# Attention stage of a perceiver block: the row of work per tile written as eight steps of one shape instead of sixteen

## The chip, the cores and the metric

The kernel runs on one core of a Trainium2 chip. The metric is the device time of one execution in microseconds (us), the median of three runs.

## The reference, cut to what matters

Three sublayers follow each other on 4096 tokens (128 sequences of 32 queries) of width 256, each with a layer norm ahead of it and a residual sum behind it:

```python
x = x + xattn(layernorm(x), ctx_1024, ...)   # 16 heads of 16, each query row looks at 257 context rows
x = x + attn(layernorm(x), ...)              # causal linear attention over 32 tokens, phi = elu + 1
x = x + ffn(layernorm(x), ...)               # 8 experts, top 2, SiLU-gated, hidden width 512
```

In the cross attention, keys and values are projections of the context of each sequence (`x2 @ wk.T`, `x2 @ wv.T`), so every sequence costs its own projections, scores, softmax and value product. The linear attention is `q . cumsum(k v) / q . cumsum(k)`. The router takes `top_k(logits, 2)`.

## The kernel before

A tile is 128 tokens, four sequences (`b` = 0 to 3); there are 32 tiles (`TILES`). One loop runs over the tiles, and every engine has its own hand-written queue for it: the function `body(i)` in each engine's block. In round `i` three tiles are in work. Tile `i` is in the cross attention (`att`), tile `i-1` in the rest of cross attention and in the linear attention up to `attend` (`rest`), tile `i-2` in its end: merging of heads, the output projection WO2, the third layer norm, router logits, the choice of experts and the ranks (`late`). `nxt` is the work for tile `i+1`. Tensor engine (PE), vector engine (DVE), scalar engine (ACT) and GpSimd (POOL) hand over by semaphores alone, and each engine runs its own list strictly in the order in which it is written.

A round is cut into 16 units `u`, four per sequence (`g = u % 4`). Scores are made for a pair of two heads groups at once, so there are eight pairs `v` in a tile. On PE, by name:

- `scores` (line 1118): six matmuls for a pair, each on half of the array's rows. It waits for the exponentials of the pair before, since both use `score_ps`.
- `transpose_probs` (line 1130): four full transposes of the pair before into `bank4`. ACT copies them out (`copy_pt`, line 400).
- `values` (line 1145): the value product, 16 short matmuls on 32 columns of the array each.
- `project` (line 1099): six full matmuls for a part of the projections of the next sequence. Parts 0 and 1 are the two halves of the keys, parts 2 and 3 the values. They write `bank0` and `bank1` in turn; ACT rounds the keys to a high part (`copy_proj`, line 389) and DVE makes the remainder (`keys_remainder`, line 732).
- the tile-level groups: `numerators_back` (line 1198), the transposes of `merged`, `xn2`, `xn3` and `xn1` (line 1072), WO2 (line 1247), `expand` (line 1256), WO1 (line 1266), the router logits (line 1271), the q and k projection of the linear attention (line 1281) and its v projection (line 1288), ranks (line 1297), `query` (line 1155), `batch_scores` (line 1175), `attend` (line 1185).

On DVE: `negative_max` (line 725) takes the maximum over the scores, on which the exponentials of ACT wait; `fold_o` (740, 743) empties the value product; `choose` (802 to 819) copies the logits out of `bank7` and picks the experts; `rank` (842 to 855), `weigh` (826 to 837), `mask_scores` (878).

On POOL: `split_heads` (581) makes the masked queries of a sequence, `ctx_remainder` (587), `stat_rows` (627) makes the rows that `expand` needs, `rstd` (560, 563) the inverse deviation of a norm, and two indirect DMAs (669) per tile write the 128 normalised rows, with their weights in two more columns, to the place of each expert. These wait for `rows_ready`, the last step of `weigh`.

Of the kernel before, what the change touches and what calls it, by code (L numbers as in the profile page):

```python
# [6 lines left out]
B, NQ, D = 128, 32, 256  # L7
# [40 lines left out]
def perceiver(nc, x, ctx_t, tail_t, w_attn, w_kv, bias_rows, bias_qk, wg, w_expert,  # L48
# [10 lines left out]
    with ExitStack() as stack:  # L59
# [305 lines left out]
        def _(act):  # L365
# [93 lines left out]
            def body(i):  # L459
                att, nxt, rest, late = phases(i)  # L460
                for u in range(UNITS):
                    b, g = u // G, u % G

                    if late and u == 3:
# [3 lines left out]
                    if late and u == 6:  # L468
                        copy_xt(i - 2, 2, xn3_t, f_ps)
                    if rest and u == 8:  # L470
                        copy_xt(i - 1, 1, xn2_t, c_ps)
                    if nxt and u == 11:
                        copy_xt(i + 1, 0, xn1_t, f_ps)
                    if nxt and u == 13:
                        copy_q(i + 1)
                    if att and u >= 2 and u % 2 == 0:
                        copy_pt(i, u // 2 - 1)
                    if rest and u == 0:
                        copy_pt(i - 1, PAIRS - 1)
                    if att and u % 2 == 0:  # L480
                        exponentials(i, u // 2)
                    if late and u == 6:

                        nc.scalar.copy(xn3[:, 1, 0:D], xn3[:, 0, 0:D]).then_inc(twin_out, 1)
                    if att and u == 4:
# [3 lines left out]
                    if late and u == 8:  # L489
# [4 lines left out]
                    if att and g == 3:  # L494
                        last_column(i, b)
                    if att and g != 2 and b < 3:
                        copy_proj(i, b + 1, min(g, 2))
                    elif att and g != 2 and nxt:
                        copy_proj(i + 1, 0, min(g, 2))
                    if att and g == 0 and (b < 2 or nxt):  # L500

                        round_ctx(i + b // 2, (b + 2) % BT)
                    if rest and u == 15:
                        act.wait_ge(av_done, i)
                        if not (isinstance(i, int) and i < 2):
                            act.wait_ge(nt_done, i - 1)
                        nc.scalar.copy(num_t[:], c_ps[:].rearrange("p (k n) -> p k n", k=G)).then_inc(num_out, 1)
                    if rest and u == 9:
                        act.wait_ge(qkb_out, i)
                        nc.scalar.activation(qk_min[:], qk_min[:], ACT.Exp).then_inc(qke_out, 1)  # L510
# [34 lines left out]
        def _(pool):  # L545
# [55 lines left out]
            def body(i):  # L601
                att, nxt, rest, late = phases(i)
                for u in range(UNITS):
                    b, g = u // G, u % G
                    if isinstance(i, int) and i == TILES and u == 3:
# [6 lines left out]
                    if isinstance(i, int) and i == TILES + 1 and u == 0:  # L612
# [5 lines left out]
                    if rest and u == 0:  # L618
# [10 lines left out]
                    if att and g == 1 and b < 3:  # L629
                        split_heads(i, b + 1)  # L630
                    if nxt and u == 15:
                        split_heads(i + 1, 0)
                    if rest and u == 2:
# [3 lines left out]
                    if nxt and u == 3:  # L637
                        rstd(i + 1, 0)
                    if late and u == 4:
                        rstd(i - 2, 2)  # L640
                    if isinstance(i, int) and i == TILES + 1 and u == 4:
# [3 lines left out]
                    if rest and u == 6:  # L645
                        rstd(i - 1, 1)
                    if att and u == 7:
# [4 lines left out]
                    if rest and u == 10:  # L652
# [4 lines left out]
                    if rest and u == 12:  # L657
# [4 lines left out]
                    if late and u == 12:  # L662
# [9 lines left out]
                    if att and g == 1 and (b < 2 or nxt):  # L672
                        ctx_remainder(i + b // 2, (b + 2) % BT)
# [35 lines left out]
        def _(dve):  # L709
# [79 lines left out]
            def add_x2(t):  # L789
# [6 lines left out]
                dve.wait_ge(x2_out, t + 1)  # L796
                norm_stats(t, 2, x2[:])
# [59 lines left out]
            def biases(t):  # L857
# [3 lines left out]
                if not first(t):  # L861
                    dve.wait_ge(av_done, t)
                nc.vector.tensor_tensor(v_aug[:, :, 0:HD], f_ps[:, 0:D].rearrange("p (h d) -> p h d", h=H),
                                        bias_sb[:, 1].rearrange("p (h d) -> p h d", h=H), ALU.add)\
                    .then_inc(v2_out, 1)
                dve.wait_ge(qk_done, t + 1)
# [14 lines left out]
            def body(i):  # L881
                att, nxt, rest, late = phases(i)
                for u in range(UNITS):
                    b, g = u // G, u % G
                    if att and u % 2 == 0:
                        negative_max(i, u // 2)
                    if rest and u == 0:
# [6 lines left out]
                    if att and u >= 3 and (u - 3) % G == 3:  # L894
                        fold_o(i, (u - 3) // G)
                    if rest and u == 2:
                        fold_o(i - 1, BT - 1)

                    if late and u == 5:
# [545 lines left out]
```

## Time and profile before

| what | value |
|---|---|
| time, median of 3 runs | 1621.44 us (1620.6 to 1622.63) |
| the profiled execution's own time | 1616.53 us |
| its span, first to last instruction | 1614.7 us |
| PE busy | 1516.0 us, 94% of the span |
| DVE, ACT, POOL busy | 64%, 53%, 51% |
| granted TensorE clock, mean | 0.982 of 2.4 GHz |
| attention rounds | up to about 1191 us, 37.1 us each |
| from there to the first expert matmul | about 63 us |
| 71 expert tiles | the rest |

A busy share counts a matmul from its start to its modelled end, and ends overlap with the next start. So the distance from one start to the next tells what a matmul costs, not its duration. Times of rows are counted from the start of the span.

### The profile page before, as it was taken

Reading aid. Unit: us, or ns where it says so; the run is one execution under the profiler, and the core shown is the slowest. Engines: PE = TensorE matmul, PEld = TensorE weight load, DVE = VectorE, ACT = ScalarE, POOL = GpSimd, SP = SyncE. Lnnn points to the kernel's source line nnn. Section 1 sums busy time; section 2 is a strip of 40 time slices with the busy share of each in tenths; the row PEclk is TensorE's granted clock in tenths of the full one; section 3 lists DMA queues with packets and bytes.
Section 4 is the critical chain, followed back from the end, with each engine's and each line's share of the span. In section 5 each row is a group of like instructions: output and inputs, shape, how many; then the busy total and the mean of one; then the engine's idle time right before and its main releaser. Section 6 shows DMA issues by size and latency. Waiting matters only on the chain.

```text
span 1614.7 us, 49877 instructions
## 1 busy us (share of the span) xinstructions
PE 1516.0 (94%) x15962; PEld 1268.6 (79%) x15963; DVE 1026.0 (64%) x2621; ACT 863.6 (53%) x2489; POOL 827.0 (51%) x991
## 2 busy tenths in 40 slices
PE   6999999999999999999999999999972899999997
PEld 5788788788888888887888888887851788888886
DVE  3566666766767666667667666666665456556554
ACT  5666666666666666666666666665630232233222
POOL 4556555655556566556555565565532233333333
PEclk9999999999999999999999999999995999999999
DMA  4222222222212222212222122212147233333332
GB/s 147 70 64 63 68 65 62 78 66 67 67 62 68 78 62 62 71 62 72 72 62 72 62 68 72 68 62 72 59 141 233 58 52 52 59 52 53 56 55 39
DMA packets 89517, 115.89 MB, mean 72 GB/s; under 512 B 9616, under 2 KB 74640, under 8 KB 89360
## 3 DMA queue, kind: packets, MB, share of 16 engines
q1 hardware_dynamic: 70240, 84.78, 17.5%
q0 software_dynamic: 17520, 30.35, 9.1%
q10 hardware_dynamic: 1728, 0.37, 0.1%
q8 instruction: 18, 0.29, 0.1%
q14 instruction: 11, 0.09, 0.0%
HBM read 79.61 MB, written 35.86 MB: 72 GB/s over the span
## 4 chain that ended last, share of the span: by engine, by line
PE 61%; DVE 14%; DMA 10%; issue 9%; ACT 4%; POOL 1%; SPq 1%; POOLq 0%; ACTq 0%; DVEq 0%
PE bank L1099 16%; PE bank L1130 7%; PE score_ps L1118 7%; PE bank L1343 6%; DMA out<-ye,to_row 4%; DMA out<-padding,to_row 4%; DVE xn L720 4%; PE bank L1145 3%; PE bank L1281 3%; PE bank L1362 3%; PE bank L1175 2%; PE bank L1155 2%; PE bank L1185 2%; PE bank L1256 2%; PE bank L1247 2%
## 5 line engine op out<-in xcount | busy, mean ns | idle before, releaser
L400 ACT COPY prob_t<-bank 128x512 f32<-128x512 f32 x256 | 150.3, 587 | 215.1 <-PE bank L1130 211.6
L432 ACT ACTIVATE prob<-score_ps,neg_max 128x257 f32<-128x257 f32 x512 | 239.2, 475 | 26.0 <-DVE neg_max L725 21.8
L587 POOL TENSOR_TENSOR ctx_lo<-ctx_sb,ctx_hi 128x516 fp32r<-128x516 f32 x128 | 167.5, 1309 | 159.7 <-ACT ctx_hi L381 159.1
L725 DVE TENSOR_REDUCE neg_max<-score_ps 128x2 f32<-128x514 f32 x256 | 176.3, 689 | 84.8 <-PE score_ps L1118 84.8
L732 DVE TENSOR_TENSOR k_lo<-bank,k_hi 128x258 fp32r<-128x258 f32 x256 | 107.8, 421 | 125.1 <-ACT k_hi L389 125.1
L1130 PE MATMUL bank<-ident_sb,prob 128*128 128x128 f32 x1024 | 168.2, 287 | 0.0
L525 ACT CAST hid_hi<-score_ps 128x512 fp32r<-128x512 f32 x71 | 41.6, 586 | 206.7 <-PE score_ps L1350 206.7
L389 ACT CAST k_hi<-bank 128x258 fp32r<-128x258 f32 x256 | 97.2, 380 | 91.5 <-PE bank L1099 89.4
L1130 PEld LDWEIGHTS bank<-ident_sb,prob 128*128 128x128 f32 x1024 | 107.8, 141 | 35.3 <-ACT prob L432 0.2
L1025 DVE TENSOR_TENSOR hid_lo<-score_ps,hid_hi 128x512 fp32r<-128x512 f32 x71 | 49.1, 692 | 126.3 <-ACT hid_hi L525 126.3
L1099 PE MATMUL bank<-kv_hi,ctx_hi 128*128 128x256 f32 x512 | 126.4, 328 | 1.5 <-DVE k_lo L732 1.5
L1099 PE MATMUL bank<-ctx_hi,kv_hi 128*128 128x258 f32 x512 | 127.8, 331 | 0.0
L1145 PE MATMUL bank<-prob_t,v_sb 128*32 128x64 f32 x4096 | 109.5, 224 | 18.4 <-DVE o_t L743 18.0
L268 POOL TENSOR_TENSOR phi_heads<-qk_phi,fold_mask_sb 128x512 f32<-128x512 f32 x32 | 47.1, 1472 | 148.7 <-DVE qk_phi L924 148.7
L1145 PEld LDWEIGHTS bank<-prob_t,v_sb 128*32 128x32 f32 x4096 | 73.3, 109 | 60.4 <-issue 52.5
L694 POOL DMA_INDIRECT out<-ye,to_row x36 | 56.3, 1565 | 121.5 <-DVE ye L1033 86.3
L391 ACT COPY v_sb<-bank 128x512 f32<-128x512 f32 x128 | 75.0, 586 | 79.7 <-PE bank L1099 79.7
L694 POOL DMA_INDIRECT out<-padding,to_row x35 | 54.7, 1564 | 107.5 <-DVE padding L1033 87.5
L627 POOL TENSOR_TENSOR stat_rows<-inv_stat,query_eye_sb 128x1024 f32<-128x1024 f32 x32 | 61.2, 1913 | 84.2 <-DVE inv_stat L893 75.5
L1099 PE MATMUL bank<-ctx_hi,kv_lo 128*128 128x258 f32 x512 | 103.4, 283 | 0.0
L1099 PE MATMUL bank<-ctx_lo,kv_hi 128*128 128x258 f32 x512 | 103.2, 283 | 0.0
L432 ACT ACTIVATION_READ_ACCUMULATOR prob<-score_ps,neg_max 128x1 f32 x512 | 103.1, 201 | 0.0
(170 smaller groups left out, 4237.5 us busy)
## 6 DMA issues: line engine op xcount, KB each, us to landing
ctx_sb<-ctx_t SPq DMA_DIRECT2D x128, 257.0 KB, 3.1
piece_sb<-w_expert SPq DMA_DIRECT2D x32, 384.0 KB, 3.3
w_rest<-piece_sb SPq DMA_DIRECT2D x32, 384.0 KB, 2.3
expert_lo<-w_rest POOLq DMA_DIRECT2D x8, 1536.0 KB, 11.0
xe<-routed SPq DMA_DIRECT2D x71, 129.0 KB
x_ln<-x SPq DMA_DIRECT2D x32, 128.0 KB, 2.4
x_res<-x SPq DMA_DIRECT2D x32, 128.0 KB, 2.7
out<-x SPq DMA_DIRECT2D x32, 128.0 KB, 1.7
```

The source lines that it names most:

```text
L389: nc.scalar.copy(k_hi[:, b % 2, k], bank_of[:, 0:M_EVEN]).then_inc(proj_out, 1)
L400: nc.scalar.copy(prob_t[:, v % 2], pt_ps[:].rearrange("p (g m n) -> p g m n", g=2, m=2))\
L432: nc.scalar.activation(prob[:, g], score_ps[:, half, 0:M], ACT.Exp, bias=neg_max[:, 2 * v + half:2 * v + half + 1], scale=1.0, accum_out=r ...
L587: nc.gpsimd.tensor_tensor(ctx_lo[:, b % 2], ctx_sb[:], ctx_hi[:, b % 2].bitcast(f32), ALU.subtract).then_inc(ctx_lo_out, 1)
L694: pool.indirect_dma_start(out.rearrange("t p d -> (t p) d"), bass.IndirectOffsetOnAxis(ap=to_row[k][:], axis=0), ye[k], None, compute_op=A ...
L725: nc.vector.tensor_reduce(neg_max[:, 2 * v:2 * v + 2], score_ps[:, :, 0:M], AX, ALU.max, negate=True)\
L732: nc.vector.tensor_tensor(k_lo[:, b % 2, k], proj_ps[(b * 3 + k) % 2][:, 0:M_EVEN], k_hi[:, b % 2, k].bitcast(f32), ALU.subtract).then_inc ...
L1099: last = mm(to, held, moved, start=(s == 0), stop=(s == len(steps) - 1))
L1118: last = mm(score_ps[:, half, 0:M_EVEN], q, (k_hi, k_lo)[x][rows, b % 2, c], start=(s == 0), stop=(s == len(PASSES) - 1))
L1130: last = tr(pt_ps[:, k * P:(k + 1) * P], prob[:, v % 2 * 2 + half, m * P:(m + 1) * P], ident_sb[:])
L1145: last = mm(o_ps[32 * q:32 * q + 32, c * 2 * NQ:(c + 1) * 2 * NQ], v_sb[:, b % 2, m, c * P + 32 * q:c * P + 32 * q + 32], prob_t[:, v % 2, ...
L1343: last = mm(dst[:], (xe_hi, xe_lo)[x][:, d], weights[w][:, d], start=(s == 0), stop=(s == len(steps) - 1))
```

## The change

The 16 units become 8 steps `p`, one per pair. In every step PE does, in this order: `scores(p)`, `values(p-2)`, `transpose_probs(p-1)`, the tile-level groups of the step, and then two parts of the projections at once (twelve matmuls). So the value product is issued one pair later than before and ahead of the transposes; both parts of the keys stand in the first step of a sequence, both parts of the values in the second. The other engines get lists of the same eight steps. Beside the regrouping:

- `v` of the linear attention is written to `bank6` (`c_ps`) and no longer to `bank7`; its projection comes after the bias of q and k has been added (`qkb_step`), its own bias (`bias_v`) after `choose`.
- `expand` stands ahead of WO2; the q and k projection stands in step 4, ahead of the transposes of `xn3`, and the logits, the v projection and the transposes of `xn1` stand in step 5.
- ACT does the exponentials of a pair ahead of the copy of the transposes.
- On POOL the two indirect DMAs move behind `split_heads` and `ctx_remainder`, to the very end of a round, and `stat_rows` moves behind the first `split_heads` of a round.

```diff
-                for u in range(UNITS):
-                    b, g = u // G, u % G
-                    if att and u % 2 == 0:
-                        scores(i, u // 2)
-                    if att and u >= 2 and u % 2 == 0:
-                        transpose_probs(i, u // 2 - 1)
...
-                    if att and u >= 3 and u % 2 == 1:
-                        values(i, u // 2 - 1)
...
-                    if att:
-                        if b < 3:
-                            project(i, b + 1, g)
...
+                for p in range(PAIRS):
+                    b, c = p // C, p % C
+                    if att:
+                        scores(i, p)
+                    if att and p >= 2:
+                        values(i, p - 2)
+                    if rest and p < 2:
+                        values(t, PAIRS - 2 + p)
+                    if att and p >= 1:
+                        transpose_probs(i, p - 1)
...
+                    if nxt and p == 5:
+                        pe.wait_ge(ln_out[0], i + 2)
...
                         if late:
                             pe.wait_ge(lg_step, 5 * r + 1)
...
+                    if att and (b < 3 or nxt):
+                        for part in (2 * c, 2 * c + 1):
+                            project(i + (b + 1) // BT, (b + 1) % BT, part)
```

The rows below are the built programs' own order, of one round; `x2` and the like are repeats, and the shape is that of the output. First PE in the last units of a round before:

```order
L1118 MATMUL score_ps<-k_hi,heads_hi 128x258 x2
L1118 MATMUL score_ps<-k_lo,heads_hi 128x258 x2
L1118 MATMUL score_ps<-k_hi,heads_lo 128x258 x2
L1130 MATMUL bank<-ident_sb,prob 128x128 x4
L1099 MATMUL bank<-kv_hi,ctx_hi 128x256 x2
L1099 MATMUL bank<-kv_lo,ctx_hi 128x256 x2
L1099 MATMUL bank<-kv_hi,ctx_lo 128x256 x2
L1185 MATMUL bank<-a_t,v_aug 32x128 x16
L1145 MATMUL bank<-prob_t,v_sb 32x64 x8
L1099 MATMUL bank<-kv_hi,ctx_hi 128x256 x2
L1099 MATMUL bank<-kv_lo,ctx_hi 128x256 x2
L1099 MATMUL bank<-kv_hi,ctx_lo 128x256 x2
```

The same place, step 7, now:

```order
L1129 MATMUL score_ps<-k_hi,heads_hi 128x258 x2
L1129 MATMUL score_ps<-k_lo,heads_hi 128x258 x2
L1129 MATMUL score_ps<-k_hi,heads_lo 128x258 x2
L1156 MATMUL bank<-prob_t,v_sb 32x64 x8
L1141 MATMUL bank<-ident_sb,prob 128x128 x4
L1196 MATMUL bank<-a_t,v_aug 32x128 x16
L1110 MATMUL bank<-kv_hi,ctx_hi 128x256 x2
L1110 MATMUL bank<-kv_lo,ctx_hi 128x256 x2
L1110 MATMUL bank<-kv_hi,ctx_lo 128x256 x2
L1110 MATMUL bank<-kv_hi,ctx_hi 128x256 x2
L1110 MATMUL bank<-kv_lo,ctx_hi 128x256 x2
L1110 MATMUL bank<-kv_hi,ctx_lo 128x256 x2
```

The value product no longer stands between two blocks of projections but between scores and transposes, and `attend` stands between transposes and projections. Next POOL from the split of `phi` to the end of a round and over into the next round, before:

```order
L268 TENSOR_TENSOR phi_heads<-qk_phi,fold_mask_sb 128x512
L661 TENSOR_TENSOR x<-x,bias_sb 128x256
L669 DMA routed<-xn,slot 33920x258 x2
L587 TENSOR_TENSOR ctx_lo<-ctx_sb,ctx_hi 128x516
L572 TENSOR_TENSOR q_lo<-q_t,q_hi 128x256
L581 TENSOR_TENSOR heads_hi<-q_hi,scaled_mask_sb 128x256
L581 TENSOR_TENSOR heads_lo<-q_lo,scaled_mask_sb 128x256
...
L627 TENSOR_TENSOR stat_rows<-inv_stat,query_eye_sb 128x1024
```

And now:

```order
L268 TENSOR_TENSOR phi_heads<-qk_phi,fold_mask_sb 128x512
L666 TENSOR_TENSOR x<-x,bias_sb 128x256
L575 TENSOR_TENSOR q_lo<-q_t,q_hi 128x256
...
L590 TENSOR_TENSOR ctx_lo<-ctx_sb,ctx_hi 128x516
L674 DMA routed<-xn,slot 33920x258 x2
...
L584 TENSOR_TENSOR heads_hi<-q_hi,scaled_mask_sb 128x256
L584 TENSOR_TENSOR heads_lo<-q_lo,scaled_mask_sb 128x256
...
L636 TENSOR_TENSOR stat_rows<-inv_stat,query_eye_sb 128x1024
```

The indirect DMAs and one more `split_heads` now stand directly ahead of `stat_rows`. Last, DVE around the copy of the logits, on which the transposes of `xn1` wait, before:

```order
L740 TENSOR_SCALAR o_even<-bank,parity_sb 128x64
L743 SCALAR_TENSOR_TENSOR o_t<-bank,parity_sb,o_even 128x2x32
...
L732 TENSOR_TENSOR k_lo<-bank,k_hi 128x258
L720 TENSOR_SCALAR xn<-x,ln 128x256
L802 COPY logits<-bank 128x8
```

And now, in step 5:

```order
L728 TENSOR_REDUCE neg_max<-score_ps 128x2
...
L735 TENSOR_TENSOR k_lo<-bank,k_hi 128x258
...
L735 TENSOR_TENSOR k_lo<-bank,k_hi 128x258
...
L743 TENSOR_SCALAR o_even<-bank,parity_sb 128x64
L746 SCALAR_TENSOR_TENSOR o_t<-bank,parity_sb,o_even 128x2x32
L944 SCALAR_TENSOR_TENSOR qk_phi<-qk_phi,qk_min 128x512
L803 COPY logits<-bank 128x8
```

Five operations, the maximum of the step included, and the phi operation now stand between the step's scores and the copy of the logits, which belong to the same step as the logits' matmuls.

## Rows read from the trace of the kernel before

**Rows 1.** Stretches of the span: busy time of each engine, granted clock, DMA.

```profile
50.00:1165.00 1115.00, 1084.45 (x12982) 899.79 (x12981) 758.09 (x1991) 709.44 (x2134) 649.75 (x780) 1.00 0.22 67
```

**Rows 2.** Timeline of PE, one pair: start, us, line, operation, repeats, idle before.

```profile
303.72 0.40 PE L1099 MATMUL bank<-kv_hi,ctx_lo 128*128 128x256 f32 x2
304.05 0.39 PE L1118 MATMUL score_ps<-k_hi,heads_hi 64*128 64x258 f32 x2
...
304.61 0.66 PE L1130 MATMUL bank<-ident_sb,prob 128*128 128x128 f32 x4
305.02 0.49 PE L1099 MATMUL bank<-ctx_hi,kv_hi 128*128 128x258 f32 x2
305.34 0.40 PE L1099 MATMUL bank<-ctx_hi,kv_lo 128*128 128x258 f32 x2
305.58 0.41 PE L1099 MATMUL bank<-ctx_lo,kv_hi 128*128 128x258 f32 x2
```

**Rows 3.** Timeline of PE, a value product between two blocks of projections.

```profile
314.38 0.40 PE L1099 MATMUL bank<-ctx_lo,kv_hi 128*128 128x258 f32 x2
314.74 0.43 PE L1145 MATMUL bank<-prob_t,v_sb 128*32 128x64 f32 x16
315.10 0.51 PE L1099 MATMUL bank<-ctx_hi,kv_hi 128*128 128x258 f32 x2
315.44 0.40 PE L1099 MATMUL bank<-ctx_hi,kv_lo 128*128 128x258 f32 x2
```

**Rows 4.** Timeline of PE, the v projection, batch scores, attend, the next round's scores.

```profile
325.57 1.03 PE L1288 MATMUL bank<-w_sb,xn_t 128*128 128x256 f32 x4
...
333.64 0.64 PE L1175 MATMUL bank<-phi_heads,qk_phi 64*32 64x128 f32 x16
...
339.01 1.08 PE L1185 MATMUL bank<-a_t,v_aug 128*32 128x128 f32 x32
...
341.14 0.39 PE L1118 MATMUL score_ps<-k_hi,heads_hi 64*128 64x258 f32 x2
```

**Rows 5.** Waits in 300 to 600 us (eight rounds): us, times, longest.

```profile
PE bank L1145 <- DVE o_t L743: 4.3, 16, 0.3
PE bank L1072 <- DVE xn L720: 3.6, 8, 0.5
```

**Rows 6.** Timeline of POOL: stat_rows, one part of split_heads, the indirect DMAs.

```profile
305.80 1.92 POOL L627 TENSOR_TENSOR stat_rows<-inv_stat,query_eye_sb 128x1024 f32<-128x1024 f32 x1 [2.65 <-DVE inv_stat L893]
...
308.25 0.61 POOL L581 TENSOR_TENSOR heads_lo<-q_lo,scaled_mask_sb 128x256 fp32r<-128x256 f32 x1
...
334.56 1.07 POOL L669 DMA_INDIRECT routed<-xn,slot  x1 [0.95 <-DVE xn L837]
335.94 0.97 POOL L669 DMA_INDIRECT routed<-xn,slot  x1 [0.30 <-issue]
```

**Rows 7.** Timeline of DVE: maximum, fold_o, keys_remainder, weigh, mask_scores.

```profile
304.72 0.69 DVE L725 TENSOR_REDUCE neg_max<-score_ps 128x2 f32<-128x514 f32 x1 [2.08 <-PE score_ps L1118]
...
308.95 0.27 DVE L740 TENSOR_SCALAR o_even<-bank,parity_sb 128x64 f32<-128x64 f32 x1
309.26 0.28 DVE L743 SCALAR_TENSOR_TENSOR o_t<-bank,parity_sb,o_even 128x64 f32<-128x64 f32 x1
309.46 0.42 DVE L732 TENSOR_TENSOR k_lo<-bank,k_hi 128x258 fp32r<-128x258 f32 x1
...
331.93 0.15 DVE L826 TENSOR_SCALAR exp_gap<-exp_gap 128x1 f32<-128x1 f32 x1
...
333.07 0.57 DVE L837 COPY xn<-pair_weight 128x2 f32<-128x2 f32 x1
...
336.01 2.29 DVE L878 TENSOR_TENSOR a_t<-bank,causal_sb 128x2048 f32<-128x2048 f32 x1
```

**Rows 8.** Two lines of weigh: ns min/median/max, first and last start.

```profile
L830 DVE COPY xn<-token_no x32: 150/744/746, 109.6 to 1234.6; 128x2 f32<-128x2 f32 x32
L837 DVE COPY xn<-pair_weight x32: 170/567/595, 110.5 to 1234.9; 128x2 f32<-128x2 f32 x32
```

More of the change, by code:

```diff
@@ L493, in body @@
                         nc.scalar.activation(exp_gap[:, 0:1], exp_gap[:, 0:1], ACT.Exp).then_inc(gap_exp, 1)
[L494 to L510, printed above, removed]
+                    if nxt and p == 6:
+                        copy_q(i + 1)
             iterations(act, body)
@@ L904, in body @@
[L904 to L910 removed]
+                    if rest and p == 3:
+                        norm_scale(i - 1, 1, x1[:], xn2[:])
+                    if more and c == 1:
+                        keys_remainder(t_next, b_next, 0)
+                        keys_remainder(t_next, b_next, 1)
@@ L1258, in body @@
                                           start=True, stop=True)
                         last.then_inc(ex_done, 1)
-                    if late and u == 5:
+                    if late and p == 2:
+                        pe.wait_ge(mt_out, r + 1)
+                        for c2 in range(C):
+                            last = mm(f_ps[:, 0:D], merged_t[:, c2], w_sb[:, WO2, c2], start=(c2 == 0),
+                                      stop=(c2 == C - 1))
+                        last.then_inc(wo2_done, 1)
@@ new lines, in body @@
+                    if rest and p == 2:
+                        pe.wait_ge(norm_out, t + 1)
+                        for c2 in range(C):
+                            last = mm(c_ps[:, 0:D], o_tail[:, c2], w_sb[:, WO1, c2], start=(c2 == 0),
+                                      stop=(c2 == C - 1))
+                        last.then_inc(wo1_done, 1)
+                    if rest and p == 3:
+                        pe.wait_ge(ln_out[1], t + 1)
+                        transposed(c_ps, xn2, xt_done[1])
@@ new lines, in body @@
+                    if rest and p == 4:
+                        pe.wait_ge(xt_out[1], t + 1)
+                        for k in range(4):
+                            w, c2 = (WQ2, WK2)[k // C], k % C
+                            for d in range(C):
+                                last = mm(c_ps[:, k * P:(k + 1) * P], w_sb[:, w, d, c2 * P:(c2 + 1) * P], xn2_t[:, d],
+                                          start=(d == 0), stop=(d == C - 1))
+                        last.then_inc(qk_done, 1)
+                    if late and p == 4:
@@ L1261, in body @@
                         pe.wait_ge(ln_out[2], r + 1)
                         transposed(f_ps, xn3[:, 0], xt_done[2])
-                    if rest and u == 5:
-                        pe.wait_ge(norm_out, t + 1)
-                        for c in range(C):
-                            last = mm(c_ps[:, 0:D], o_tail[:, c], w_sb[:, WO1, c], start=(c == 0), stop=(c == C - 1))
-                        last.then_inc(wo1_done, 1)
-                    if late and u == 6:
+                    if late and p == 5:
```

272 lines of the change are left out of this document (135 added, 137 removed).

## The prediction

> **What bounds the kernel now.** I read the stretches first. Between 50 and 1165 us PE is busy for 1084 of 1115 us, at the full granted clock of 2.4 GHz [rows 1], so in the attention rounds, three quarters of the time, PE is the engine to watch. One round lasts 341.14 - 304.05 = 37.1 us [rows 2, 4]. Then the waits: per round PE stands about 0.54 us before value products (DVE's `fold_o` is late) and 0.45 us before the transposes of a norm [rows 5], 0.98 us in all. The rest, 36.1 us, looks busy, but not all of it is work, which the PE timeline shows by the distance from one start to the next. Two projection matmuls in a stream take 0.24 us (305.34 to 305.58). From the last two projections to the scores it is 0.33, and the second pair of projections after a block of another kind comes 0.32 to 0.35 us after the first [rows 2, 3]. The array changes there between full matmuls, halves of rows (scores) and 32-column pieces (value product). Each such change costs PE 0.1 to 0.2 us in which nothing flows.
>
> **The change: switches.** Per pair, before, with the distances between starts: last projections to scores 0.33, scores 0.56, transposes 0.41, first projections 0.32, then 0.24 [rows 2]; to the value product 0.36 (0.33 where nothing is waited for), value product 0.36, first projections 0.34, then 0.24 [rows 3]. Sum 3.14 us. Now: to scores 0.33, scores 0.56, value product 0.36, transposes 0.41, first projections 0.32 and four more pairs at 0.24: 2.94 us. So 0.20 us less per pair, 1.6 us per round. I take the change from scores to value product to cost what the one from scores to transposes costs, and that from value product to transposes what it costs into projections; neither pair of neighbours occurs before. Bounds: each could be free (0.1 us better per pair) or cost 0.1 more, 0.8 us per round either way.
>
> Some of it is given back. Before, `expand`, the batch scores and `attend` were followed by another tiled block (scores or a value product), which had to be entered anyway. Now each is followed by projections. Leaving a tiled block for full matmuls costs about 0.2 us (0.1 ahead of the first, 0.1 ahead of the second pair [rows 3]), and `attend` also has to be entered from the transposes, 0.1 more: 0.2 + 0.2 + 0.33 = 0.73 us. Net 0.87 us less per round.
>
> The Trainium skill ("TensorEngine Tiling (Array Packing)", Key Properties) says that changing the tiling mode drains TensorE, in whatever direction. The trace agrees as to the fact, with 0.33 where 0.24 would do. A flat price per change would count the changes alone: 36 per round before (four per pair and four around the tile-level groups), 32 now; at the 0.2 us that leaving a tiled block costs, 0.8 us saved in place of 0.87. I keep the sum by rows.
>
> **The change: the old waits.** The value product is now two steps behind, so `fold_o` has a whole step more; the place of the norm wait moves too. I take off all 0.98 us and look for what is late next. Without stalls the round is 37.1 - 0.98 - 0.87 = 35.25 us. Of this 8 x 2.94 are the bare steps; the tile-level groups take the rest, 11.7 us.
>
> **What is late next.** I walked each engine through a round, with durations of the rows. Three places come out.
>
> *Expand, step 1.* `expand` waits for `stat_rows`, and on POOL the indirect DMAs and a `split_heads` now stand ahead of it. The chain starts in step 6. The batch scores begin 2.05 us into it (bare part 1.41 us up to the end of the transposes, ranks 0.4, four small matmuls at the transposes' pace of 0.41 for four, a short wait for the phi split of DVE), `mask_scores` starts 2.37 us later (333.64 to 336.01) and takes 2.29 us [rows 4, 7]: it ends 6.7 us into a step of about 5.85 us. DVE then does in step 7 the maximum (0.69), two `keys_remainder` (0.42 each), `fold_o` (0.51) and `weigh`. An operation that doesn't depend on the one before starts 0.08 us before its end (309.46 against 309.26 + 0.28) [rows 7]. That puts the start of `weigh` at 2.6 us of step 7. `weigh` took 1.7 us (331.93 to 333.64), but two of its copies took 0.74 and 0.57 where they can take 0.15 and 0.17 [rows 7, 8]; POOL is idle now at this point, so I take 0.8 us: `rows_ready` at 3.4. Then 0.95 until the first DMA is issued, 1.07, 0.30, 0.97 [rows 6] bring POOL to 6.7; `split_heads` 2 x 0.61 to 7.9; `stat_rows` 1.92 to 9.85 us. PE reaches `expand` after step 7 (2.94 + `attend` 0.9 + its exchange 0.33 = 4.18), step 0 (2.94 + 0.44), 1.41 and two transposes, 0.22: 9.2 us. New stall: 0.7 us. Bounds: with the first 0.95 hidden nothing is left; with `weigh` at its old length 1.5 us.
>
> *Transposes of `xn1`, step 5.* They go into `bank7`, from which DVE must first have copied the logits of the same step. DVE's list after the step's scores: maximum from 0.67 us after their start [rows 2, 7], two `keys_remainder`, `fold_o`, the phi operation (512 elements, about as long as the maximum), the copy 0.15: 3.25 us into the step. PE is there at 1.41 + logits 0.42 (four again) + v projection 0.86 (1.03 less its overlapping end [rows 4]) = 2.7. Stall 0.6 us; bounds 0.3 (phi earlier) and 0.9 (no overlaps on DVE).
>
> *Transposes of `xn2`, step 3.* The chain x1, statistics, POOL's `rstd`, `norm_scale` still lies between WO1 and them, with about one step between, and `norm_scale` also stands behind the step's maximum: ready 1.75 us into the step, PE is there at 1.41, and its projections then wait 0.1 for the key remainder behind. I take 0.5, about what the old wait was [rows 5]; bounds 0 and 1.1 (held by POOL as `weigh`'s copies were).
>
> Sum 1.8 us. 35.25 + 1.8 = 37.05 us: the round comes out as before within 0.1 us. This holds for the 28 rounds that have all four kinds of work. The first three lack some of the new stalls and gain 1.6, 1.2 and 0.7 us. Behind the last round everything is a chain: the v projection (1.03 us) leaves the way to phi, `expand` no longer waits for WO2 and the ranks are no longer ahead of phi; `choose` gets in between phi and its split. I put 3 us of gain there, between 0 and 5. The clock and the expert stage are not touched.
>
> Together 28 x 0.05 + 3.5 + 3 = 8 us less. The profiled execution took 1616.5 us (its span 1614.7), the median of the runs is 4.9 above; so 1609 for such an execution and 1621.4 - 8 = 1614 us (rounded up) for the median.
>
> **Rivals.**
> 1. *Stalls balance gain*, as above: 1614, own range 1600 to 1628. Chance 0.4. For it: each chain is read from rows. Against: three numbers of half a microsecond each have to come out.
> 2. *The chains are short enough.* If POOL prepares the first DMA while it waits (0.95 us) the expand stall is gone: 28 x 0.7 = 20 us more gain, 1594 us. For it: the 0.95 is called a wait for DVE's last copy in the rows [rows 6], and could in part be the copy's own ending. Against: it is on the row after the copy had ended (334.56 against 333.64). If the norm wait vanishes also, 1580. Chance 0.25.
> 3. *POOL sets the pace at `expand`* (the other side). Every 0.1 us that `rows_ready` comes later than 3.4 us into step 7 is 0.1 us per round. `weigh` at its old 1.7 us makes the stall 1.6: 28 x 0.9 = 25 us more, 1639. It is slower than before from 3.7 us on. For it: `weigh` is last in DVE's list behind `mask_scores`, and its copies were slow in nearly all rounds (median 744 and 567 ns [rows 8]). Against: POOL has nothing to do just then. Chance 0.3.
> 4. *The new neighbours save nothing*: changes from scores to value product and on to transposes cost as much as those removed, 0.1 more each: 28 x 1.6 lost of the gain, up to 1655. Chance 0.05; against it, the cost into transposes is the smallest that rows 2 show.
>
> The page "SBUF — State Buffer" of the Trainium skill (SBUF: two separate sides) holds that DVE and GpSimd share a port pair as an exclusive lock. That is rival 3's way to lateness should `ctx_remainder` still run when `weigh` begins; in my walk it is through about a third of a microsecond before, and if it isn't, the time is rival 3's.
>
> **How the numbers follow.** 0.2% (3.2 us) is about what a measurement of this kernel can tell from no change. Faster than that is below 1618.2: rival 1 lies there in six cases of ten, rival 2 wholly: 0.24 + 0.25, 0.49. Within: 0.18 of rival 1 and a little of 3, 0.10. Slower: the rest of 1, nearly all of 3, and 4: 0.41. The range takes rival 2's first form and rival 3 whole: 1590 to 1643.
>
> **What the profile after would show.** Right: projections in a row of six pairs at 0.24 us; value product between scores and transposes, 2.9 to 3.0 us for a bare step; no wait of a value product for `o_t`; new PE waits before `expand` (for POOL's `stat_rows`) near 0.7, before `xn1` near 0.6 and before `xn2` near 0.4 us; a round of 37.0. Wrong: a round at 36 or less means that a stall was hidden, most likely that of `expand`; above 37.6, that one is larger, or that scores now wait for exponentials, which need 0.67 + 0.69 us and then ACT's two activations out of the 2.94 us there are.

## The result, and the profile after

| what | before | after |
|---|---|---|
| median | 1621.53 us (1620.6 to 1622.63, 4 runs) | 1603.76 us (1602.45 to 1604.71, 4 runs) |
| the profiled execution's own time / span | 1616.53 / 1614.7 us | 1604.24 / 1602.4 us |
| one round, mean of rounds 4 to 30 | 37.10 us | 36.55 us |
| last pair's scores to first expert matmul | 66.9 us | 70.9 us |

The ratio is 0.989 (0.9878 to 0.9903): 17.8 us faster, where 7.5 were forecast. The first two steps of a round after, on PE (start, us, line, operation, repeats, idle before), answer to [rows 2, 3]:

```profile
301.28 0.39 PE L1129 MATMUL score_ps<-k_hi,heads_hi 64*128 64x258 f32 x2
...
301.84 0.43 PE L1156 MATMUL bank<-prob_t,v_sb 128*32 128x64 f32 x16
302.20 0.66 PE L1141 MATMUL bank<-ident_sb,prob 128*128 128x128 f32 x4
302.70 0.60 PE L1208 MATMUL bank<-ident_sb,qk_min 128*128 128x128 f32 x4
303.05 0.48 PE L1110 MATMUL bank<-ctx_hi,kv_hi 128*128 128x258 f32 x2
303.38 0.40 PE L1110 MATMUL bank<-ctx_hi,kv_lo 128*128 128x258 f32 x2
...
304.67 0.39 PE L1129 MATMUL score_ps<-k_hi,heads_hi 64*128 64x258 f32 x2
...
306.80 1.08 PE L1255 MATMUL bank<-stat_rows,expand_sb 128*64 128x256 f32 x8 [0.35 <-POOL stat_rows L636]
```

Step 0 is the bare step and four transposes: 304.67 - 301.28 = 3.39 us. It takes 0.56 us to the value product, 0.36 from there to the transposes, and 0.24 between projections in a row. 2.94 + 0.44 = 3.38 was the forecast. The busy time answers to [rows 1]: PE has work in 1068 of 1100 us, still at the full granted clock, so it is still the engine to watch.

```profile
50.00:1150.00 1100.00, 1068.38 (x13000) 898.46 (x12998) 758.88 (x1993) 716.85 (x2140) 635.37 (x781) 1.00 0.22 68
```

The last step of the round, with `attend`, and the next round's scores answer to [rows 4]:

```profile
334.65 0.66 PE L1141 MATMUL bank<-ident_sb,prob 128*128 128x128 f32 x4
335.24 1.08 PE L1196 MATMUL bank<-a_t,v_aug 128*32 128x128 f32 x32
336.25 0.51 PE L1110 MATMUL bank<-kv_hi,ctx_hi 128*128 128x256 f32 x2
...
337.86 0.39 PE L1129 MATMUL score_ps<-k_hi,heads_hi 64*128 64x258 f32 x2
```

The round is 337.86 - 301.28 = 36.58 us. The waits of PE in 300 to 600 us (us in total, times, longest) answer to [rows 5]; none is for `o_t` any more:

```profile
PE bank L1255 <- POOL stat_rows L636: 3.1, 9, 0.3
PE bank L1083 <- DVE logits L803: 3.1, 8, 0.4
PE bank L1083 <- DVE xn L723: 1.3, 8, 0.2
```

The three places are those that were named. At two of them, `expand` and `xn1`, the idle time in the view is less than what the place costs, as the experiments show. POOL at the end of a round answers to [rows 6]:

```profile
334.41 1.29 POOL L590 TENSOR_TENSOR ctx_lo<-ctx_sb,ctx_hi 128x516 fp32r<-128x516 f32 x1
337.88 1.07 POOL L674 DMA_INDIRECT routed<-xn,slot  x1 [2.19 <-DVE xn L838]
339.26 0.97 POOL L674 DMA_INDIRECT routed<-xn,slot  x1 [0.30 <-issue]
340.25 0.63 POOL L584 TENSOR_TENSOR heads_hi<-q_hi,scaled_mask_sb 128x256 fp32r<-128x256 f32 x1
...
341.39 1.92 POOL L636 TENSOR_TENSOR stat_rows<-inv_stat,query_eye_sb 128x1024 f32<-128x1024 f32 x1
```

And DVE in that stretch answers to [rows 7], and one of the two copies of `weigh` over all rounds (ns min/median/max) to [rows 8]; the other took 168 to 171 ns:

```profile
332.24 2.29 DVE L882 TENSOR_TENSOR a_t<-bank,causal_sb 128x2048 f32<-128x2048 f32 x1 [1.61 <-PE bank L1186]
...
336.22 0.14 DVE L827 TENSOR_SCALAR exp_gap<-exp_gap 128x1 f32<-128x1 f32 x1
...
336.79 0.17 DVE L838 COPY xn<-pair_weight 128x2 f32<-128x2 f32 x1
```

```profile
L831 DVE COPY xn<-token_no x32: 148/149/150, 116.8 to 1220.8; 128x2 f32<-128x2 f32 x32
```

Step 7 begins at 333.74. `weigh` begins 2.48 us into it (walked in the prediction: 2.6) and is done at 336.96, which is 3.2 us into it (walked: 3.4). The copies are short in every round, for POOL's `ctx_remainder` has ended at 335.70. The first DMA begins 0.92 us after the end of the last copy, as before (334.56 after 333.64 [rows 6, 7]). `stat_rows` ends at 343.31, `expand` begins at 343.36, 9.62 us after the start of step 7 (walked: 9.85).

### The profile page after: what moved, and what is told of

Read it like the earlier page. It is cut to its first block, busy times and chain, and to the rows that moved or that the text cites. A ratio compares the mean times of both kernels' runs of the same rounds, so it can differ in the third digit from the quotient of the medians.

```text
span 1602.4 us, 49908 instructions
## 1 busy us (share of the span) xinstructions
PE 1501.9 (94%) x15962; PEld 1269.8 (79%) x15963; DVE 1023.6 (64%) x2621; ACT 868.7 (54%) x2489; POOL 809.8 (51%) x991
## 4 chain that ended last, share of the span: by engine, by line
PE 63%; issue 12%; DVE 10%; POOL 7%; DMA 4%; ACT 1%; POOLq 1%; SPq 0%; DVEq 0%; ACTq 0%
PE bank L1110 16%; PE bank L1355 10%; PE score_ps L1129 6%; PE bank L1374 5%; PE bank L1141 4%; PE bank L1279 4%; POOL stat_rows L636 4%; DVE k_lo L735 3%; PE bank L1186 3%; PE bank L1156 2%; PE bank L1083 2%; PE bank L1255 2%; PE bank L1166 2%; PE bank L1262 2%; DMA out<-padding,to_row 2%
## 5 line engine op out<-in xcount | busy, mean ns | idle before, releaser
L389 ACT CAST k_hi<-bank 128x258 fp32r<-128x258 f32 x256 | 93.0, 381 | 58.5 <-PE bank L1110 57.3
L1110 PE MATMUL bank<-kv_hi,ctx_hi 128*128 128x256 f32 x512 | 115.6, 307 | 4.2 <-DVE k_lo L735 4.2
L1110 PE MATMUL bank<-ctx_hi,kv_hi 128*128 128x258 f32 x512 | 118.2, 312 | 0.0
L674 POOL DMA_INDIRECT routed<-xn,slot x64 | 65.8, 1028 | 96.3 <-DVE xn L838 84.2
L882 DVE TENSOR_TENSOR a_t<-bank,causal_sb 128x2048 f32<-128x2048 f32 x32 | 73.3, 2291 | 51.6 <-PE bank L1186 51.6
L1110 PE MATMUL bank<-kv_lo,ctx_hi 128*128 128x256 f32 x512 | 102.8, 282 | 0.0
L1110 PE MATMUL bank<-kv_hi,ctx_lo 128*128 128x256 f32 x512 | 102.3, 281 | 0.0
```

Source lines behind the costliest of these rows:

```text
L389: nc.scalar.copy(k_hi[:, b % 2, k], bank_of[:, 0:M_EVEN]).then_inc(proj_out, 1)
L1110: last = mm(to, held, moved, start=(s == 0), stop=(s == len(steps) - 1))
```

## The experiments

Each edit was made in the kernel after, unless it is said otherwise. The ratios are to the kernel before as it ran beside each experiment: 1621.3 us beside the first four (`expand`, `xn1`, both, the order of the switches), 1620.1 beside the others. The steps are distances between the starts of scores, means of rounds 4 to 30. In the kernel after, steps 0 to 7 are 3.38, 4.76, 4.67, 3.68, 4.95, 5.06, 5.92 and 4.12 us.

**The stall at `expand`.** `stat_rows` goes ahead of the first `split_heads` of a round.

```diff
-                    if att and c == 0 and b < 3:
-                        split_heads(i, b + 1)
...
                     if rest and p == 0:
                         pool.wait_ge(last_copied, i * BT)
...
+                    if att and c == 0 and b < 3:
+                        split_heads(i, b + 1)
```

> The changed kernel (rounds of 36.55 us) with one exchange on POOL: stat_rows stands ahead of the first split_heads of a round. Theory 1: PE's stall before expand (0.43 us per round) is POOL's list, in which the two indirect DMAs and a split_heads of 1.2 us stand ahead of stat_rows. Then step 1 falls from 4.76 to about 4.35 us, the round to 36.1, and the time by 28 x 0.42 and about 1 us behind the last round, to 1591 us. Rival: what expand really waits for is something else of the same moment (the merged heads of DVE, the copy of num_t), or the gain turns into a longer stall in step 3 or 5: no change within 2 us of the changed kernel's 1603.8.

1591.68 us (1588.87 to 1592.84), ratio to before 0.9813 (0.98 to 0.9826). Round 36.15, step 1 4.36; the others stay within 0.01. Waits of PE in 300 to 600 us, all of them:

```profile
PE bank L1083 <- DVE logits L803: 3.0, 8, 0.4
PE bank L1083 <- DVE xn L723: 1.3, 8, 0.2
```

So `expand` cost 0.40 us a round: 28 x 0.40 = 11.2 of the 12.1 us by which the medians differ. The gain of about 1 us behind the last round, also expected, did not come: there `expand` still begins 9.4 us after the last scores, as the indirect DMAs alone still stand ahead of `stat_rows`.

**The stall at `xn1`.** The copy of the logits is taken out of `choose` and goes ahead of `fold_o` and of the phi operation.

```diff
-            def choose(r):
+            def copy_logits(r):
                 dve.wait_ge(lg_done, r + 1)
                 nc.vector.tensor_copy(logits[:], f_ps[:, 0:E]).then_inc(lg_step, 1)
...
+                    if late and p == 5:
+                        copy_logits(i - 2)
                     if att and c == 1 and b > 0:
                         fold_o(i, b - 1)
```

> The changed kernel with one exchange on DVE: the copy of the logits in step 5 stands right behind the two keys_remainder, ahead of fold_o and of the phi operation. Theory 1: PE's stall before the transposes of xn1 (0.55 us per round) is this copy coming too late. Then step 5 falls from 5.06 to about 4.5 us, the round to 36.0, the time by 28 x 0.55 = 15 us to 1588 us. Rival: phi, which now comes about 0.2 us later on DVE, delays the phi split and with it the batch scores in step 6, and part of the gain goes there: 1592 to 1598 us.

1601.62 us (1599.28 to 1601.77), 0.9874 (0.9859 to 0.9889). Step 5 fell from 5.06 to 4.46, so the stall was worth 0.60; step 6 rose from 5.92 to 6.45. The gain is smaller than theory and rival had it, though the place at which the rival put the loss is right. First the new wait of PE in 300 to 600 us, then PE and DVE over the place:

```profile
PE bank L1190 <- issue: 5.3, 8, 0.7
```

```profile
327.78 0.51 PE L1314 MATMUL bank<-chosen_any,tri_sb 128*128 128x8 f32 x4
328.96 0.64 PE L1190 MATMUL bank<-phi_heads,qk_phi 64*32 64x128 f32 x16 [0.67 <-issue]
```

```profile
323.88 0.17 DVE L802 COPY logits<-bank 128x8 f32<-128x8 f32 x1
...
324.50 0.68 DVE L948 SCALAR_TENSOR_TENSOR qk_phi<-qk_phi,qk_min 128x512 f32<-128x512 f32 x1
...
327.24 0.42 DVE L866 TENSOR_TENSOR v_aug<-bank,bias_sb 128x256 f32<-128x256 f32 x1
327.57 0.68 DVE L728 TENSOR_REDUCE neg_max<-score_ps 128x2 f32<-128x514 f32 x1
328.18 0.68 DVE L268 TENSOR_TENSOR phi_heads<-qk_phi,fold_mask_sb 128x512 f32<-128x512 f32 x1
```

PE comes 0.6 us sooner, but DVE runs with hardly a gap from the logits over `choose` and `bias_v` to the phi split (328.18 + 0.68 = 328.86), for which the batch scores wait. The view calls that wait "issue"; the end of the split just ahead of 328.96 gives it away. Over steps 5 and 6 DVE's list set the pace, and 0.52 of 0.60 us was given back one step later: the kernel after already stood within 0.08 us a round of DVE's pace here.

**Both.**

> Both exchanges at once. Theory 1: the two stalls have separate causes, and the gains add: round 35.6 us, 1576 us. Rival: PE gets ahead of DVE or POOL elsewhere (mask_scores to weigh to the indirect DMAs, the xn2 norm), so that the second gain is worth less than half of what it is alone: 1583 us or more.

1591.42 us (1588.63 to 1592.79), 0.981 (0.9797 to 0.9824), round 36.07: step 1 4.36, step 5 4.45, step 6 6.45. That is the rival's outcome, and by a wide margin: the two edits add up (0.40 and 0.08 us a round), but the second is worth almost nothing.

**The phi split ahead of `choose`**, on top of both.

```diff
+                    if rest and p == 5:
+                        split_phi(nc.vector, 0).then_inc(phi0_out, 1)
                     if late and p == 5:
                         choose(i - 2)
...
-                    if rest and p == 6:
-                        split_phi(nc.vector, 0).then_inc(phi0_out, 1)
```

> The kernel with both exchanges (stat_rows first, logits copied first; rounds of 36.07 us) and DVE's phi split moved from behind the maximum of step 6 to right behind the phi operation in step 5, ahead of choose. Theory 2: once the copy of the logits is early, PE waits at the batch scores of step 6 (step 6 grew from 5.92 to 6.45 us) because the whole DVE list of step 5, then the maximum and the phi split lie ahead of them; without maximum and split in that chain the batch scores are free when bias_v is done. Step 6 falls to about 5.8, the round to 35.4, the time to 1573 us. Rival: what holds them is choose and bias_v, or POOL's part of phi: step 6 stays above 6.2, 1585 us or more.

1572.93 us (1571.8 to 1574.28), 0.9706 (0.969 to 0.9722). Round 35.55: step 5 stays at 4.46, step 6 is back at 5.92. PE at that place, and DVE:

```profile
322.03 0.61 PE L1314 MATMUL bank<-chosen_any,tri_sb 128*128 128x8 f32 x4
322.57 0.64 PE L1190 MATMUL bank<-phi_heads,qk_phi 64*32 64x128 f32 x16
```

```profile
319.46 0.69 DVE L268 TENSOR_TENSOR phi_heads<-qk_phi,fold_mask_sb 128x512 f32<-128x512 f32 x1
```

DVE's part of the split is done at 320.15, 2.4 us before PE wants it. So it was DVE's split that the batch scores had waited for, late because of what stood ahead of it in the list. The round is 0.52 us shorter, 14.6 us over 28 rounds, and the last pair starts 16.8 us sooner. The medians differ by 18.5, of which about 1 us may be the machine, since the kernel before was 1.2 us faster beside this run. All of it for one operation that moved up in a list.

**`attend` beside the value product.** On top of it, `attend` of step 7 goes ahead of the transposes, so that two groups of 32 columns stand side by side.

```diff
                         values(t, PAIRS - 2 + p)
+                    if rest and p == 7:
+                        attend(t)
                     if att and p >= 1:
                         transpose_probs(i, p - 1)
...
-                    if rest and p == 7:
-                        attend(t)
```

> The kernel of the run with the early phi split, and on PE attend moved from behind the transposes of step 7 to right behind the value product, which has the same tiling. Theory 1 (price by kind of exchange): two changes of tiling fewer per round, step 7 falls from 4.12 to about 3.8 us, the round by 0.33, 9 us in all below the other run; only if mask_scores is done by then (it ends about 0.8 us into the step, attend would start at 0.8). Rival: attend waits for mask_scores and nothing is gained, or less than 3 us.

1566.3 us (1564.86 to 1568.23), 0.967 (0.9654 to 0.9686), the fastest version: 6.6 us less, where 9 were expected. Step 7 fell from 4.12 to 3.86:

```profile
324.61 0.43 PE L1160 MATMUL bank<-prob_t,v_sb 128*32 128x64 f32 x16
324.89 1.08 PE L1200 MATMUL bank<-a_t,v_aug 128*32 128x128 f32 x32
```

`attend` begins 0.28 us after the value product, where transposes, which are full matmuls, begin 0.36 after it.

**The stall at `xn2`.** On top of that, the scaling of the second norm goes ahead of the maximum of step 3.

```diff
+                    if rest and p == 3:
+                        norm_scale(i - 1, 1, x1[:], xn2[:])
                     if att:
                         negative_max(i, p)
...
-                    if rest and p == 3:
-                        norm_scale(i - 1, 1, x1[:], xn2[:])
```

> The kernel of the run with attend moved, and on DVE the norm of xn2 ahead of the maximum of step 3. Theory 1: the stall before the xn2 transposes (about 0.3 us, step 3 at 3.68 us) is DVE's maximum ahead of the norm; step 3 falls to about 3.4 us, 28 x 0.3 = 8 us less than the run before. Rival: the inverse deviation from POOL is ready only about 1 us into the step, so the maximum, the exponentials and then the scores of step 4 come later, and PE waits there instead: step 3 at 3.6 us or more, no gain.

1577.74 us (1576.89 to 1579.13), 0.9737 (0.9721 to 0.9753): slower by 11.4 us. Step 3 rose from 3.68 to 4.05, and PE waits there for another:

```profile
PE bank L1114 <- DVE k_lo L735: 4.5, 9, 0.5
```

The wait for `xn` is gone, and the key remainders, behind both in DVE's list, now hold the projections. The rival's outcome came, though at another place than the scores of step 4. The new order only changed what PE waits for, and for longer.

**The order of the switches.** In the kernel after, the value product goes behind the transposes and nothing else changes.

```diff
                     if att:
                         scores(i, p)
+                    if att and p >= 1:
+                        transpose_probs(i, p - 1)
...
                     if att and p >= 2:
                         values(i, p - 2)
...
-                    if att and p >= 1:
-                        transpose_probs(i, p - 1)
```

> The changed kernel with the value product behind the transposes of the step instead of between scores and transposes, nothing else moved. Theory 1, price by kind of exchange: four changes of the array's tiling per pair again in place of three, 0.20 us more per pair, 1.6 per round, less 0.33 where attend now follows the value product in its own mode, and less what the three stalls (expand, xn2, xn1) shrink when PE comes 0.2 us later: steps 0, 2, 4 longer by 0.2 each, step 7 shorter by 0.1, rounds of 37.3 to 37.8, 1623 to 1639 us. Rival: the gain of the change came from the longer rows of projections and the waits taken away, not from the neighbourhood of value product and scores: rounds within 0.2 us of 36.55, 1600 to 1609 us.

1616.24 us (1614.69 to 1618.23), 0.9967 (0.9955 to 0.998): 12.5 us over the kernel after. The round is 36.95 us. Steps 3.53, 4.75, 4.87, 3.68, 5.15, 5.06, 5.92 and 3.99. The steps 0, 2, 4 and 7 did what was expected of them, but both ranges for the round and the time were missed: the result lies between theory and rival. Step 0, from which a price can be read:

```profile
304.81 0.66 PE L1141 MATMUL bank<-ident_sb,prob 128*128 128x128 f32 x4
305.40 0.43 PE L1156 MATMUL bank<-prob_t,v_sb 128*32 128x64 f32 x16
305.76 0.66 PE L1208 MATMUL bank<-ident_sb,qk_min 128*128 128x128 f32 x4
```

From the transposes to the value product it is 0.59 us, where it was 0.50 to the next transposes (302.20 to 302.70). This order has one change of the array's tile size more in every step but the last. In the kernel after PE goes from full matmuls (128*128) to scores (64*128), to the value product (128*32) and back to full: three changes. Here the transposes, which are full, stand between scores and value product: four. Over a round the rows have 38 changes here, 32 in the kernel after, 36 before and 30 with `attend` beside the value product. Steps 0, 2 and 4, with one change more each, are 0.15 to 0.20 longer. Steps 1, 3, 5 and 6 have one more too and are no longer: there another engine sets the time, and the change hides in a wait; those for `stat_rows` and for the logits fell from 3.1 us to 1.4 and 1.5 in 300 to 600 us. In step 7 the value product stands beside `attend`, which makes one change less, and the step is 0.13 shorter. With `attend` moved it was two changes less and 0.26 shorter.

**The value product alone**, in the kernel of before.

```diff
                         scores(i, u // 2)
+                    if att and u >= 4 and u % 2 == 0:
+                        values(i, u // 2 - 2)
+                    if rest and u in (0, 2):
+                        values(t, PAIRS - 2 + u // 2)
...
-                    if att and u >= 3 and u % 2 == 1:
-                        values(i, u // 2 - 1)
-                    if rest and u == 1:
-                        values(t, PAIRS - 1)
```

> The kernel before with the move of the value product alone: in every even unit the order is scores, value product of two pairs back, transposes; the odd units keep projections and tile-level groups. All lists of the other engines as before. Theory 1 (price by kind of exchange): 37.10 - 1.56 for the exchanges - 0.54 for the waits on fold_o + 0.2 and 0.33 where batch scores and attend are now followed by projections = 35.5 us per round if nothing else is late; the norm waits that stand in units 5, 7 and 10 take part of it back, up to 0.8 us: 35.5 to 36.3, 1571 to 1596 us. Rival: the gain of the change came from the regrouping into eight steps and twelve projections in a row: rounds of 36.8 or more, 1612 us or more.

1638.23 us (1632.6 to 1639.7), 1.0107 (1.0089 to 1.0126): slower, where the theory had 1571 to 1596. The time lies in the rival's range, but the waits below, and not the length of a row of projections, make it so. Steps 0 to 7 of the kernel before, counted from scores to scores, are 3.58, 5.22, 4.40, 4.76, 6.14, 3.62, 5.37 and 3.99 us; here they are 3.38, 5.50, 4.41, 5.04, 6.06 (7.55 in some rounds), 3.23, 5.36 and 4.28. Steps 0 and 5 show the gain of 0.2 and more; in step 5 a wait for `o_t` has gone too. In step 1 WO2 now waits for the copy of `merged_t` on ACT. In step 7 `attend` lost the tiled block behind it, which makes one change more, and the next scores come 0.46 us after the last projections in place of 0.32; the two are 0.28 together. And in step 3 PE comes to the transposes of `xn2` long before the norm does. Waits of PE in 300 to 600 us, then PE at such a place, then the stretches behind it (busy us of PE, PE load, DVE, ACT, POOL, granted clock, DMA share, GB/s):

```profile
PE bank L1072 <- DVE xn L720: 11.1, 16, 1.2
PE bank L1247 <- ACT merged_t L466: 1.8, 8, 0.2
```

```profile
212.32 0.44 PE L1072 MATMUL bank<-ident_sb,xn 128*128 128x128 f32 x2 [1.23 <-DVE xn L720]
```

```profile
213.10:216.50 3.40, 3.40 (x32) 3.00 (x31) 1.26 (x5) 1.48 (x7) 0.20 (x1) 0.50 0.26 103
216.50:222.00 5.50, 5.50 (x59) 5.07 (x58) 2.71 (x10) 2.13 (x8) 1.28 (x1) 1.00 0.24 72
```

A round takes 37.25 us, and every fifth 38.74: the granted clock is 0.50, 1.2 GHz, for 3.4 us there. Six such rounds of the 28 cost 9 us, about half of what the run is slower by; but at 37.25 a round is longer than before (37.10) at the full clock too. So in the old lists of the other engines the gain in changes is lost to waits. It needs the new places of their work, or others that were not tried.

## Why the prediction was right in direction and half in size

**Right.** That PE is the engine to watch; the bare step of 2.94; the places of the three new stalls, and that none is left for `o_t`; the size of the stalls at `xn1` (0.60, forecast 0.6) and at `xn2` (3.68 - 2.94 - 0.22 = 0.52, forecast 0.5; worked out, not taken away by any run). What the prediction did not see is that DVE's list stood only 0.08 us a round behind the stall at `xn1`. The order scores, value product, transposes is 0.15 to 0.20 us cheaper in the steps in which PE sets the pace, as the rows of before had given (the sum of the old rows for a pair is 3.13, not 3.14, which makes 0.19).

The Trainium skill ("TensorEngine Tiling (Array Packing)", Key Properties) says that changing the tiling mode drains TensorE. The trace agrees: one change more or less is worth 0.13 to 0.20 us in each of the steps above in which PE sets the pace. Whether the price also depends on the kinds, as the prediction's sum by rows assumed, no run separates: it had 0.87 us a round by rows and 0.8 by a flat price, and both fit.

**Wrong, in the round.** It was forecast at 37.05 us and is 36.55. Two terms of the sum were mis-sized, and these are the steps that failed:

- The stall at `expand`: 0.7, measured 0.40. The walk had `stat_rows` done at 9.85 us, and `expand` could begin at 9.62: `weigh` begins 0.12 sooner and takes 0.74, not 0.8, and the two halves of `split_heads` take 1.14 together, not 1.22, since POOL's operations overlap a little. PE is there at 9.62 - 0.40 = 9.22, as walked. The remaining 0.05 was rounded up.
- The round without stalls: 35.25, now 36.55 - 0.40 - 0.60 - 0.52 = 35.03, where the 0.52 is the one worked out above. The exchange around `attend` is worth 0.26 (4.12 to 3.86), not 0.33. And the old waits were taken off at their idle time. Before the transposes of `xn2` that is 0.45 us in the rows of before, but they begin 0.85 after the projections ahead of them, where such transposes come 0.24 after projections elsewhere in the round: about 0.61, an estimate, since no run took this wait away. With the 0.08 of gain that the sum for eight pairs had too much, which goes the other way, this makes 0.07 + 0.16 - 0.08 = 0.15 of the 0.22; the rest is in no single row.

```profile
320.80 0.40 PE L1099 MATMUL bank<-kv_hi,ctx_lo 128*128 128x256 f32 x2
321.65 0.44 PE L1072 MATMUL bank<-ident_sb,xn 128*128 128x128 f32 x2 [0.45 <-DVE xn L720]
```

Together 0.5 us, 28 times, are 14 us of gain that were not forecast.

**Wrong, behind the rounds.** 3 us of gain were put there; it is 2.6 us of loss. From the start of the last round to its last pair 1.4 us were gained (31.18 to 29.74), but from there to the first expert matmul it takes 4.0 us more. In the last round after:

```profile
1171.68 0.39 PE L1129 MATMUL score_ps<-k_hi,heads_hi 64*128 64x258 f32 x2
...
1181.13 1.58 PE L1255 MATMUL bank<-stat_rows,expand_sb 128*64 128x256 f32 x8 [1.93 <-POOL stat_rows L636]
```

and before:

```profile
1188.52 0.39 PE L1118 MATMUL score_ps<-k_hi,heads_hi 64*128 64x258 f32 x2 [0.50 <-ACT prob L432]
...
1196.14 1.08 PE L1256 MATMUL bank<-stat_rows,expand_sb 128*64 128x256 f32 x8
```

`expand` begins 9.45 us after the last scores, before 7.62. POOL does its two indirect DMAs at 1176.79 and 1178.16 and only then `stat_rows`; the chain that was walked for the round stands in the tail too, and there PE has no projections to fill it. The prediction left it out. In the first experiment, where `stat_rows` stands ahead of `split_heads`, `expand` is no sooner here (9.43), so it is the two DMAs that hold it. In the tail the granted clock is also lower, 0.68:

```profile
1150.00:1245.00 95.00, 52.90 (x492) 40.28 (x491) 47.00 (x168) 22.13 (x62) 27.66 (x36) 0.68 0.57 171
```

against 0.73 in the like stretch of before:

```profile
1165.00:1260.00 95.00, 51.47 (x487) 38.61 (x486) 50.79 (x170) 22.30 (x62) 29.60 (x37) 0.73 0.56 171
```

Of the other 2.2 us, 0.9 lie behind the last indirect DMA, whose rows come back for the first expert 17.67 us later, before 16.73. How much of the remaining 1.2 us is clock and how much chain no run separates.

**The start.** The first scores come at 21.7 us, before at 19.4. The prediction had no term for it. PE waits for the first key remainder:

```profile
17.72 0.77 PE L1110 MATMUL bank<-kv_hi,ctx_hi 128*128 128x256 f32 x2 [2.75 <-DVE k_lo L735]
18.28 0.63 PE L1110 MATMUL bank<-kv_lo,ctx_hi 128*128 128x256 f32 x2
18.71 0.63 PE L1110 MATMUL bank<-kv_hi,ctx_lo 128*128 128x256 f32 x2
```

Before, this wait is 1.49 us and ends at 16.95, 0.77 sooner; ACT's rounding of the context, which waits for a DMA, is 0.77 sooner as well (14.90 and 15.67). The other 1.51 us are pace: the pairs of projections come 0.43 us apart, before 0.24, and the granted clock is 0.58 from 17.7 to 21.7 us, against 1.00 in the like stretch of before. In the variants of the kernel after, the first scores come at 20.7 to 22.5 us. Why the DMA lands later is open.

**The sum.** Start +2.3, first three rounds -2.65 (forecast -3.5), 28 rounds -15.0 (-1.4), last round -1.4, to the experts +4.0, experts +0.7: -12.1 us by these rounded terms, and the spans differ by 12.3. So the prediction had 14 us of gain too little in the rounds and 9 us too much outside them, and the two cancel for the most part. For an execution like the profiled one the forecast was 1609, and it took 1604.2; that it came so near is in part luck.

The medians differ by 17.8. The profiled execution of before was 4.9 us under its median, that of the kernel after 0.5 over, and the prediction had added the 4.9 in full. The median was forecast at 1614 and is 1603.8, so half of the miss of 10 us is this one term. What it consists of can be narrowed down. Nine more executions of the kernel before took 1616.6 to 1623.0 us: the one at 1616.6 had a mean granted clock of 0.982, as the profiled one of 1616.5 had, and the two at 0.978 took 1621.7 and 1623.0. So the profiled execution was a fast one of its kernel, and the 4.9 goes with the clock. In which stage the others lost it is not shown. The four executions of the kernel after are all at 0.977 to 0.979.

**The rivals.** The second (POOL prepares the first DMA while it waits) did not occur: 0.92 us lie between the last copy and the DMA. The third did not occur: the copies took 149 and 169 ns. Nor the fourth: 0.56 from scores to value product and 0.36 on to the transposes are the distances that were assumed. The mechanism of the first is the one that happened, with an `expand` stall 0.3 smaller than stated, so that stalls and gain do not balance.

## What to carry to other kernels

Where a hand-written order lets PE wait, take each wait away by itself and look at the step behind it. One edit was worth 0.60 us in its step and 0.08 in the round; when one more operation in the same engine's list was moved, the other 0.52 came too. Where a stall is the difference of two chains of ten microseconds, an error of 2% in the walk is a third of the stall. A chain found in the steady rounds has to be walked once more in the last. Count the changes of tile size in a round, and price them from start to start in the trace: six more of them, for the same three groups in another order, cost the kernel 12.5 us. And read the granted clock of the profiled execution beside that of others before the distance to the median goes into a forecast.

## What the runs showed of the hardware

- At both places from which a wait of PE was taken away, it had cost more than the idle time that the view gives. At `xn1` 0.38 us idle stood in the rows and 0.60 us came back in the step; at `expand` 0.35 and 0.40.
- One change of the array's tile size more or less was worth 0.13 to 0.20 us where PE set the pace. Part of it shows in the distance between two groups: transposes begin 0.36 us after the value product, `attend`, which has the same tile size, 0.28.
- POOL's indirect DMA begins 0.92 us after the end of the copy that it waited for, in the kernel before and in the kernel after, where POOL had stood idle for 2.2 us; 0.30 lie between two of them. Small copies of DVE take 149 and 169 ns when POOL is idle and took 744 and 567 at the median before [rows 8], when it was at work: its addition ran from 332.88 to 333.61, and the copy that began at 333.07 ended at 333.64 [rows 7]. That fits what the Trainium skill ("SBUF — State Buffer", SBUF: two separate sides) says: DVE and GpSimd share a port pair as an exclusive lock.
- In the kernel with the value product alone moved, PE stood 1.2 us for `xn2` in every steady round. Seven times in the rounds, at 62.9, 213.1, 400.8, 588.5, 776.3, 964.0 and 1151.7 us, the granted clock went to 0.50 for 3.4 us right behind the wait. The kernel after, whose waits in 300 to 600 us are at most 0.4 us, shows a granted clock of 1.00 from 50 to 1150 us. The kernel after is at the lower level for a while at its start too, behind a wait of 2.75 us. That the wait brings the lower level is not shown by itself.
